# Second version of an eight-core decoder kernel: routing weights as rows from a scratch, taps from a scratch, sums closed in PSUM, other places for the work of layer 1

### What does this kernel compute?

```python
x = x + L0_attn(layernorm(x), Wq, Wk, Wv, Wo)                     # 16 heads, 4 KV heads, rotary, causal
x = x + L0_xattn(layernorm(x), k, fside_S2_0, ctx, ctx, 8)        # y = conv(v*x2, k) + skip*(v*x2); out = sum_i y*x1
# 16 experts of width 176, top 6 of 16, and a shared one of 352
x = x + L0_ffn(layernorm(x), ...)                                 # y += c_e * ((silu(x@W1+b1) * (x@W3+b3)) @ W2 + b2)
x = x + L1_attn(layernorm(x), W_q, W_kv, W_o)                     # FFT per head, l2-normalised, cumsum of the keys, inverse FFT
x = x + L1_xattn(ctx, ctx, layernorm(x), ssm_kernel, D, 8)        # y = conv(k*v, ssm_kernel) + D*(k*v); out = sum_i y*q
x = x + L1_ffn(layernorm(x), Wr, Wg, Wu, Wd)                      # 8 experts of 256, top 2
```

### What was edited?

Only part of it is told by its short name. It does the following:

- Routing: slots 0 to 2 keep the spreading matmul. For slots 3 to 10, SyncE stores the 16 rows of routing weights to a DRAM scratch once, and loads each of them back, repeated over the partitions of its unit, into an SBUF buffer (128 KB for each unit). The gated unit then lies in PSUM and the weights in SBUF. The table shrinks from 704 to 192 KB.
- Taps of layer 1: instead of one 2 MB load, the kernels (16 x 256) are loaded, D is added to their first tap on 16 partitions in one instruction, they are stored to a scratch, and loaded as shifted rows in two loads, 5 heads in attention 0 and 11 in convolution 0. The 16 VectorE instructions on the diagonals go. The context for the products is stored in reverse order of its channels, and a second copy in plain order is loaded for convolution 0.
- Sums: in convolution 0, attention 1 and convolution 1, TensorE adds x into the PSUM sum with an identity matmul; VectorE takes statistics and normalises straight from PSUM, ScalarE copies the sum to x, each batch row by itself.
- Attention 1: the inverse square roots, scaling, cumulative sum and turning run for each batch row by itself. Convolution 1 splits two of its products in halves, and gives one half to GpSimd.
- Heads and folds move: two heads run at the end of attention 0, heads 2 to 4 and the folds in convolution 0, 5 and 6 behind its last transposes, 7 to 9 in experts 0, 10 to 15 in attention 1, none in convolution 1.

```diff
+    def variance_of_sum(self, dve, b, total):
+        self.settle(dve, dve.bn_stats(self.stats[:, b, :], total))
+        self.settle(dve, dve.bn_aggr(self.mv[:, b, :], self.stats[:, b, :]))
+        dve.tensor_scalar(self.vare[:, b:b + 1], self.mv[:, b, 1:2], EPS, None, ALU.add).then_inc(self.var_done, 1)
+    def save_sum(self, act, k, b, total):
+        act.wait_ge(self.var_done, norm_of(k) * B + b + 1)
+        act.activation(self.x[:, b, :], total, ACT.Copy).then_inc(self.x_added, 1)
+    def normalise_sum(self, dve, k, b, total):
+        dve.wait_ge(self.x_added, (k - 1) * B + b + 1)
+        dve.wait_ge(self.rstd_done, norm_of(k) * B + b + 1)
+        dve.tensor_scalar(self.xn[:, b, :], total, self.mv[:, b, 0:1], self.rstd[:, b:b + 1],
+                          ALU.subtract, ALU.mult).then_inc(self.xn_done, 1)
...
+    def load_kernel(self, sp):
         dram = self.core.dram
-        sp.dma_start(self.taps[:, :, :], dram["taps1"]).then_inc(self.taps_loaded, 16)
-        sp.dma_start(self.dcol[:, :], bass.AP(dram["L1_xattn_D"].tensor, 0, [[0, P], [1, CH]])).then_inc(self.taps_loaded, 16)
+        sp.dma_start(self.delayed[:, P:P + D], dram["L1_xattn_ssm_kernel"]).then_inc(self.kernel_loaded, 16)
+        sp.dma_start(self.skip[:, :], dram["L1_xattn_D"].rearrange("(h a) -> h a", a=1)).then_inc(self.kernel_loaded, 16)
+    def zero_delay(self, pool):
+        pool.memset(self.delayed[:, 0:P], 0.0).then_inc(self.zeroed, 1)
+    def add_skip(self, dve):
+        dve.wait_ge(self.kernel_loaded, 32)
+        first = self.delayed[:, P:P + 1]
+        dve.tensor_tensor(first, first, self.skip[:, :], ALU.add).then_inc(self.skip_added, 1)
+    def store_kernel(self, sp):
+        sp.wait_ge(self.zeroed, 1)
+        sp.wait_ge(self.skip_added, 1)
+        sp.dma_start(self.core.dram["delayed1"], self.delayed[:, :]).then_inc(self.kernel_stored, 16)
+    FIRST_TAPS = 5
+    def load_taps(self, sp, heads):
+        rows = bass.AP(self.core.dram["delayed1"].tensor, heads.start * (P + D) + 1, [[1, P], [P + D, len(heads)], [1, D]])
+        sp.dma_start(self.taps[:, heads.start:heads.stop, :], rows).then_inc(self.taps_loaded, 16)
...
-    def add_skip(self, dve, heads):
-        for h in heads:
-            dve.wait_ge(self.taps_loaded, 32)
-            near = self.taps[:, h, 0:P]
-            dve.scalar_tensor_tensor(out=near, in0=self.core.ident[:, :], scalar=self.dcol[:, h:h + 1], in1=near,
-                                     op0=ALU.mult, op1=ALU.add).then_inc(self.skip_added, 1)
...
+    ORDER = ([("head", h) for h in range(0, 2)] + [("fold", f) for f in range(0, 4)] +
+             [("head", 2), ("fold", 4), ("head", 3), ("fold", 5)] + [("head", h) for h in range(4, CH)])
+    STEP = {what: k for k, what in enumerate(ORDER)}
...
+        ahead.load_kernel(sp)
         load_in(3)
         load_out(1)
         ring.load(sp, 0)
-        ahead.load_taps(sp)
+        ahead.store_kernel(sp)
+        ahead.load_first_taps(sp)
...
             if 2 <= m < M - 2:
                 project_out(m - 2)
+        fill(0)
         turn_probs(M - 2)
-        fill(0)
...
-        ahead.add_skip(dve, LATE_SKIPS)
...
+        ahead.load_last_taps(sp)
...
-        pe.wait_ge(o_done, CH)
-        for b in range(B):
+        for b in range(B):
+            pe.wait_ge(skip_added, b + 1)
+            pe.matmul(ps_n[b][:, 0:D], ident[:, :], x[:, b, :], start=True, stop=False, skip_group_check=True)
+            pe.wait_ge(o_done, CH)
             for c in range(DC):
-                last = pe.transpose(ps_n[b][:, c * P:(c + 1) * P], oT[:, c * B + b, :], ident[:, :])
+                last = pe.matmul(ps_n[b][:, c * P:(c + 1) * P], oT[:, c * B + b, :], ident[:, :], start=False, stop=c == DC - 1,
+                                 is_transpose=True, skip_group_check=True)
             last.then_inc(back_done, 1)
+        for b in range(B):
+            fill(3 + b)
...
+        for b in range(B):
+            core.save_sum(act, 2, b, ps_n[b][:, 0:D])
+            keep(3 + b)
...
-        dve.wait_ge(skip_added, 1)
-        core.norm_vector(dve, 2, lambda b: ps_n[b][:, 0:D], lambda b: dve.wait_ge(back_done, b + 1))
+        for b in range(B):
+            dve.wait_ge(back_done, b + 1)
+            core.variance_of_sum(dve, b, ps_n[b][:, 0:D])
+        for b in range(B):
+            core.normalise_sum(dve, 2, b, ps_n[b][:, 0:D])
...
+    def store_rows(self, sp, wholeT):
+        rows = wholeT[Layer0.whole:Layer0.whole + Layer0.experts, :]
+        sp.dma_start(self.core.dram["weight_rows"], rows).then_inc(self.rows_stored, 16)
+        sp.wait_ge(self.rows_stored, 16)
+    def load_rows(self, sp, spread, slot):
+        if slot >= Layer0.routed_slots:
+            return
+        k = slot - self.BY_MATMUL
+        rows = self.core.dram["weight_rows"].tensor
+        for c, lo, hi, expert in self.pieces(slot):
+            sp.dma_start(spread[lo:hi, NC * k + c, :], bass.AP(rows, expert * T, [[0, hi - lo], [1, T]])).then_inc(
+                self.rows_loaded[k], 16)
+    def rows_ready(self, dve, slot):
+        dve.wait_ge(self.rows_loaded[slot - self.BY_MATMUL], 16 * len(self.pieces(slot)))
...
-            if routed(slot):
+            if table16.by_matmul(slot):
...
-                gated = m if routed(slot) else h
+                gated = m[0:R, q, :] if table16.by_matmul(slot) else ps_c[q][0:R, 0:T] if routed(slot) else h[0:R, q, :]
                 if not routed(slot):
                     wait_from(dve, sig.h_lo, n - L - 1)
-                dve.scalar_tensor_tensor(out=gated[0:R, q, :], in0=ps_u(n, R), scalar=consts.bias[0:R, slot, 1, c:c + 1],
...
-            dve.wait_ge(sig.spread_done, n + 1)
             wait_from(dve, sig.h_lo, n - L - 1)
-            dve.tensor_tensor(h[0:R, q, :], m[0:R, q, :], ps_c[q][0:R, 0:T], ALU.mult).then_inc(sig.h_done, 1)
+            if table16.by_matmul(slot):
+                dve.wait_ge(sig.spread_done, n + 1)
+                gated, weights = m[0:R, q, :], ps_c[q][0:R, 0:T]
+            else:
+                table16.rows_ready(dve, slot)
+                gated, weights = ps_c[q][0:R, 0:T], spread[0:R, n - NC * table16.BY_MATMUL, :]
+            dve.tensor_tensor(h[0:R, q, :], gated, weights, ALU.mult).then_inc(sig.h_done, 1)
...
-            if cfg.biased and 2 <= n < 2 + CH - EARLY_SKIPS:
-                ahead.add_skip(dve, [EARLY_SKIPS + n - 2])
...
+            if cfg.biased:
+                if slot == 0:
+                    sp.wait_ge(sig.cellT_done, 2)
+                    table16.store_rows(sp, wholeT)
+                for ahead_of in range(2):
+                    table16.load_rows(sp, spread, table16.BY_MATMUL + 2 * slot + ahead_of)
...
+        def add_input(b):
+            pe.wait_ge(q_copied, b + 1)
+            for c in range(DC):
+                pe.matmul(ps_o[b][:, c * P:(c + 1) * P], xT[:, b, c * P:(c + 1) * P], ident[:, :], start=c == 0, stop=False,
+                          is_transpose=True, skip_group_check=True)
...
+        fill(0)
+        pe.wait_ge(ahead.raw_loaded, 16 * ahead.RAW_LOADS)
+        sum_values(0)
+        add_input(0)
+        fill(1)
+        turn(0)
+        fill(2)
+        sum_values(1)
+        add_input(1)
+        project_out(0)
+        turn(1)
+        project_out(1)
+        fill(3)
...
+        norms(0, KEYS)
+        norms(0, QUERIES)
+        invert(0)
+        scale_values(0)
+        norms(1, KEYS)
+        norms(1, QUERIES)
+        multiply(0)
+        invert(1)
+        scale_values(1)
+        multiply(1)
+        for b in range(B):
+            dve.wait_ge(out_done, b + 1)
+            core.variance_of_sum(dve, b, ps_o[b][:, 0:D])
+        for b in range(B):
+            core.normalise_sum(dve, phase + 1, b, ps_o[b][:, 0:D])
...
+    FIRST_HALF, SECOND_HALF, BOTH = range(0, CW // 2), range(CW // 2, CW), range(0, CW)
+    ON_VECTOR = ((0, 0, FIRST_HALF), (0, 0, SECOND_HALF), (0, 1, BOTH), (1, 1, FIRST_HALF))
+    ON_GPSIMD = ((1, 0, BOTH), (1, 1, SECOND_HALF))
+    BACK = ((0, 0, FIRST_HALF), (0, 0, SECOND_HALF), (1, 0, BOTH), (0, 1, BOTH), (1, 1, FIRST_HALF), (1, 1, SECOND_HALF))
...
+        def take_input(b):
+            pe.wait_ge(core.x_added, (phase - 1) * B + b + 1)
+            pe.matmul(ps_o[b][:, 0:D], ident[:, :], x[:, b, :], start=True, stop=False, skip_group_check=True)
...
-EARLY_SKIPS = 8
-SKIPS_AT, LATE_SKIPS = {5: (0, 1), 6: (2, 3, 4, 5)}, (6, 7)
-END_ATTENTION0 = Place((0, 3), folds=range(0, 2))
-AT_CONV0 = Place((4, 5), folds=range(2, 4))
-IN_CONV0 = (Place((4, 5), folds=range(4, 5)), Place((4, 5), folds=range(5, 6), heads=range(0, 2)),
-            Place((4, 5), heads=range(2, 3)))
-AT_EXPERTS0 = Place((4, 5), heads=range(3, 6))
-IN_EXPERTS0 = (Place((4, 5)), Place((4, 5), heads=range(6, 7)), Place((4, 5)), Place((4, 5)),
-               Place((4, 5), heads=range(7, 8)))
-IN_ATTENTION1 = (Place((4, 5), heads=range(8, 9)), Place((7, 5)), Place((7, 5), heads=range(9, 13)),
```

(135 more changed lines are left out.)

197 lines of the change are left out of this document (86 added, 111 removed).

### Where does the old version spend its time?

The page is one execution under the profiler, slowest core; times in us unless marked ns, Lnnn a source line. Parts: engine busy times, 40 slices in busy tenths (PEclk is TensorE's granted clock), DMA queues, the critical chain, the costliest instruction groups (busy, mean ns, idle before and its releaser), DMA issues.

```text
span 219.4 us, 4498 instructions; the slowest of 8 cores (217.2 to 219.4 us)
## 1 busy us (share of the span) xinstructions
PE 204.6 (93%) x1501; PEld 189.5 (86%) x1501; DVE 159.7 (73%) x414; ACT 127.3 (58%) x314; POOL 140.2 (64%) x155
## 2 busy tenths in 40 slices
PE   7798899999898997999999999998988899999994
PEld 6587699999777996998999999997966899999993
DVE  2696978788865797536999988985558865666833
ACT  2448858778785702628675677765664076556530
POOL 2015997989785794938788886764076265665721
PEclk9999999999999999699999999999999998888888
DMA  5984699889505600170455445562104004440001
GB/s 102 298 293 140 203 301 295 255 233 253 185 4 153 173 0 0 31 242 18 152 199 207 165 143 176 207 193 99 51 0 146 0 9 137 145 143 3 0 0 49
DMA packets 12262, 29.65 MB, mean 135 GB/s; under 512 B 2256, under 2 KB 5200, under 8 KB 11984
## 3 DMA queue, kind: packets, MB, share of 16 engines
q1 hardware_dynamic: 12240, 29.37, 42.9%
HBM read 29.10 MB, written 0.26 MB: 134 GB/s over the span
## 4 chain that ended last, share of the span: by engine, by line
PE 71%; DVE 17%; issue 4%; ACT 2%; DMA 2%; POOL 1%; SPq 0%; DVEq 0%; POOLq 0%; ACTq 0%
PE bank L122 16%; PE bank L123 15%; PE bank L124 15%; DVE c_oT L1147 3%; DMA a_w_raw<-in_L_attn_in 2%; PE bank L648 2%; PE bank L678 2%; PE bank L646 2%; PE bank L1792 2%; PE bank L645 2%; PE bank L1632 2%; PE bank L686 1%; PE bank L671 1%; PE bank L1329 1%; DVE stats L212 1%
## 5 line engine op out<-in xcount | busy, mean ns | idle before, releaser
L138 POOL TENSOR_TENSOR f_h_l<-f_h,f_h_h 128x256 fp32r<-128x256 f32 x39 | 31.6, 810 | 29.8 <-ACT f_h_h L134 29.8
L122 PE MATMUL bank<-f_xT_h,in_h 128*128 128x256 f32 (+1 forms) x164 | 48.3, 295 | 0.0
L123 PE MATMUL bank<-f_xT_l,in_h 128*128 128x256 f32 (+1 forms) x164 | 48.0, 293 | 0.0
L124 PE MATMUL bank<-f_xT_h,in_l 128*128 128x256 f32 (+1 forms) x164 | 48.0, 293 | 0.0
L138 POOL TENSOR_TENSOR in_l<-in_raw,in_h 128x512 fp32r<-128x512 f32 x26 | 34.5, 1330 | 2.1 <-DVE xn L224 1.4
L122 PEld LDWEIGHTS bank<-f_xT_h,in_h 128*128 128x128 f32 (+1 forms) x164 | 33.2, 202 | 0.0
L123 PEld LDWEIGHTS bank<-f_xT_l,in_h 128*128 128x128 f32 (+1 forms) x164 | 33.1, 202 | 0.0
L124 PEld LDWEIGHTS bank<-f_xT_h,in_l 128*128 128x128 f32 (+1 forms) x164 | 33.0, 201 | 0.0
L134 ACT ACTIVATE in_h<-in_raw 128x1024 fp32r<-128x1024 f32 x21 | 22.2, 1056 | 16.1 <-PE bank L124 16.1
L122 PE MATMUL bank<-out_h,f_h_h 128*128 128x256 f32 (+1 forms) x82 | 26.0, 317 | 1.1 <-issue 0.8
L123 PE MATMUL bank<-out_l,f_h_h 128*128 128x256 f32 (+1 forms) x82 | 23.7, 289 | 0.0
(11 more groups left out here) (220 smaller groups left out, 579.7 us busy)
## 6 DMA issues: line engine op xcount, KB each, us to landing
in_raw<-in_L_in SPq DMA_DIRECT2D x21, 512.0 KB, 3.8
out_raw<-in_L_out SPq DMA_DIRECT2D x21, 256.0 KB, 4.1
taps_sb<-in_taps SPq DMA_DIRECT2D x2, 2048.0 KB, 11.9
a_w_raw<-in_L_attn_in SPq DMA_DIRECT2D x3, 768.0 KB, 6.5
a_wo_raw<-in_L_attn_out SPq DMA_DIRECT2D x4, 512.0 KB, 4.7
a_w_raw<-in_L_attn_in SPq DMA_DIRECT2D x3, 256.0 KB, 5.6
picked<-in_pick SPq DMA_DIRECT2D x1, 704.0 KB, 13.5
x<-in_x SPq DMA_DIRECT2D x1, 256.0 KB, 2.8
```

Of the source, the lines that this page charges most:

```text
L122: pe.matmul(out, lh, rh, start=start, stop=False, **more)
L123: pe.matmul(out, lh, rl, start=False, stop=False, **more)
L124: return pe.matmul(out, ll, rh, start=False, stop=stop, **more)
L138: return eng.tensor_tensor(dst, src, hi.bitcast(F32), ALU.subtract)
```

### How fast was the old version?

| | before |
|---|---|
| time, median of 3 | 221.09 us (221.07 to 221.12) |
| profiled execution | 221.4 us, span 219.4 us on its slowest core (others 217.2 to 217.9) |
| TensorE busy | 204.6 us (93%), 1501 matmuls |
| VectorE busy | 159.7 us (73%) |
| ScalarE busy | 127.3 us (58%) |
| GpSimd busy | 140.2 us (64%) |
| chain that ended last | TensorE 71%, VectorE 17%, issue 4%, ScalarE 2%, DMA 2%, GpSimd 1% |
| DMA | 29.65 MB, 135 GB/s mean |

### What happened to the run time?

Change in run time: +1.9%.

| | before | after |
|---|---|---|
| time of the executions compared | 221.08 us median beside the change; 219.7 to 221.5 us in all others of this document but one of 235.9 | 224.53 and 225.51 us |
| ratio to before | | 1.0192, 95% interval 1.0111 to 1.0273 |
| profiled execution | 221.4 us, spans 217.2 to 219.4 | 225.51 us, spans 216.1 to 223.7 |
| TensorE busy, matmuls | 204.6 us, 1501 | 202.9 us, 1491 |
| DMA | 29.65 MB, 12262 packets | 31.53 MB, 16918 packets |

The kernel became slower by 1.9%. Two further executions had one die at a lower clock for long (243 us) and are left out of the ratio.

What follows compares the result with a forecast made beforehand. TensorE was taken to bound most of the kernel, and a chain through VectorE and GpSimd between stages. 1.9 + 1.7 + 1.6 + 0.6 + 0.6 - 0.6 = 5.8 us, so 221.1 becomes 215.3 us, between 212.3 and 218.3.

Steps and rivals of the forecast that it cites:

- The step that failed: Experts 0: rows of the removed spreading matmuls come by DMA, 2 MB at DMA share 0.45, with no new wait expected.
- the other side: Row loads or taps delay expert weights behind them on SyncE, or the clock falls: about 222 us; chance of slower 0.07.
- The spreading matmuls: Experts 0: 16 of 22 go, each taking 0.12 us of the chain, a gain of 1.9 us.
- The taps: Additions to the taps, 0.8 us each, leave VectorE; four were 1.53 us of the chain; gain 0.6 us.
- The sums in PSUM: Additions to x leave the chain: 0.9 us at convolution 0's end, 0.4 us at each of two later norms; 1.7 us.
- 0.8 us for the norms: Norms behind attention 1 and convolution 1: additions to x go, 0.4 us gained at each.
- 1.6 for attention 1: Attention 1: two heads (1.3 us) move earlier and VectorE's chain is overlapped by batch row; 1.6 us of 16.
- 0.6 for convolution 1: Convolution 1 starts its transposes half a product sooner, a gain of 0.6 us.
- The 0.6 us set against all gains: Cost of identity matmuls bringing x into PSUM, partly on the path, and of ScalarE's copies: 0.6 us.
- The clock: Experts 1: the clock, already 0.84, might fall further with a busier TensorE, eating the gain; time about 222 us.

### Why was the prediction wrong?

**The step that failed: that the rows come by DMA in a stage whose DMA share is 0.45, and so bring no new wait.** The prediction had the time fall from 221.1 to 215.3 us; it rose to 224.5 to 225.5 us. The cause is the loads that replace the 16 spreading matmuls. Without them, and with all else of the change, the kernel took 215.6 to 218.3 us, 0.989 of before; with them 1.019. They bring 2 MB in 26 loads in 1 KB packets, issued by SyncE in four blocks, each in front of the next expert weights. A mean share over 63 us says nothing about such a burst: from 97 to 125 us the DMA share of core 0 went from 0.50 to 0.81, weight loads took 7.95 and 12.29 us instead of 4.1, ScalarE waited 14.6 us for them, TensorE 8.1 us for ScalarE and 1.4 us more in gaps that the profile puts down to nobody. On six of eight cores it came back at half the clock, for 3.4 or 6.8 us; on core 0 that is some 2.3 us more, an estimate from a step of 0.21 instead of 0.12 us for 26 matmuls. Experts 0 grew from 63.2 to between 65.8 and 73.2 us, by the core.

**The burst alone is not enough, and the address alone is not either.** Up to 128 partitions read the same 1 KB. With as many loads of the same size from a table of 128 different rows (the weights are then not those of the routing) the time was 0.988 of before; with the reads of one address kept, but one slot's rows instead of two between weight loads, 0.981 (216.1 us); with both 0.973 (214.4 us). Either mend takes away most of the loss. The prediction named loads that delay expert weights as the other side, at 222 us, but gave slower a chance of only 0.07; it looked at the bytes, and not at what stands in front of what in SyncE's order nor at what is read. What makes reads of one address slow no record here shows, nor whether it is the address or that the source is a scratch written just before. Late issue alone does not explain the delay: with the table of 128 rows the first weight load behind the rows was issued as late as in the change (100.4 us, 95.2 before), and experts 0 of that core lasted 63.1 us instead of 73.2. How much it adds is open.

**The spreading matmuls were worth 1.4 us, not 1.9.** Where the rows hold up nothing (different addresses, one slot at a time), experts 0 lasted 61.1 us against 62.5 with all matmuls. The step, 16 matmuls of 0.12 us each, was right in kind and 0.5 us too large.

**The taps: 0.6 us of gain forecast, none came.** The 16 additions on VectorE did go, four of them 1.53 us on the chain of waits. But the one that replaces them, 16 x 1 elements, took 1.53 us itself and stood on the chain too, since with two inputs in SBUF it waited for GpSimd's sum. In attention 0 the change reached the normalisation behind it 1.0 us later than before (68.29 against 67.26 us on core 0). At 53 us it was already 0.8 us behind (53.54 against 52.74); the two heads put in after that took up what the four removed additions gave, and a little more. With one input the instruction took 0.20 us. The Trainium skill (SBUF — State Buffer, "SBUF: two separate sides") calls the pair of ports that VectorE and GpSimd share "an **exclusive lock**, not a bandwidth split", taken by a VectorE instruction with two SBUF inputs against a GpSimd instruction that reads SBUF; the trace agrees, with both ends 0.01 us apart. I had counted instructions of VectorE that go, and none that comes.

**The sums in PSUM: 1.7 us forecast, far less came.** In convolution 0 the lost microsecond of attention 0 was won back: experts 0 starts at 86.5 instead of 86.9 us, 1.4 us better by this stage. But attention 1 and convolution 1 together went from 23.7 to 23.0 us, where 0.8 us for the norms, 1.6 for attention 1 and 0.6 for convolution 1, 3.0 in all, were forecast. Attention 1 became 0.3 us shorter (15.3 to 15.0) and convolution 1 0.4 us (7.5 to 7.2). In convolution 1 TensorE's transposes now follow a GpSimd product of 1.97 us on the chain, where they followed a VectorE product of 1.23 us before. Work was taken off VectorE's chain and the next engine's stood there. The 0.6 us set against all gains, for the identity matmuls and copies, was not measured by itself.

In attention 1 something else stood in the way, which I had not counted: a VectorE instruction on the chain, with two inputs in SBUF, now ran beside GpSimd's splitting of weights and ended with it (core 0; after: VectorE twice, for the first and the second batch row, and GpSimd; then before, where GpSimd stood still):

```profile
164.89 0.94 DVE L1865 SCALAR_TENSOR_TENSOR a_scratch<-a_rn,a_norm 128x32 f32<-128x32 f32 x1
...
168.84 0.19 DVE L1865 SCALAR_TENSOR_TENSOR a_scratch<-a_rn,a_norm 128x32 f32<-128x32 f32 x1
```

```profile
164.50 1.28 POOL L138 TENSOR_TENSOR in_l<-in_raw,in_h 128x512 fp32r<-128x512 f32 x1
```

```profile
157.37 0.23 DVE L1717 SCALAR_TENSOR_TENSOR a_scratch<-a_rn,a_norm 128x64 f32<-128x64 f32 x1
```

The two ends are 0.05 us apart, and 0.75 us is nearly half of the 1.6 forecast for this stage. No run took it apart.

**The clock went the other way.** I feared that a busier TensorE would push the clock of experts 1 below 0.84. It rose to 1.00: experts 1 lasted 37.4 instead of 40.7 us, 3.3 us that the prediction did not have and without which the change would look worse still. What raised it is not shown. It also flatters the best kernel here. With both mends it took 214.4 us, close to the 215.3 forecast, but that is luck: on cores whose mean clock was 0.997 or more, the spans were 213.6 to 215.2 us before and 211.1 to 212.7 with both mends, about 3 us less, and 5.8 were forecast.

### What carries over to other kernels?

Before a load is put in for a matmul that costs 0.12 us, look at what the same issuing engine sends behind it and at the DMA share in that very stretch, not at the stage's mean. Send such loads in small parts between the loads that someone waits for, and do not let many partitions read one address in a burst if it can be had otherwise. A removed instruction is worth what the next engine in the chain allows: list for each stage who would end it next. Where GpSimd works beside it, give a small VectorE instruction one SBUF input; and when work moves, look at which instructions with two now run beside GpSimd. Last, compare stages and cores at the same granted clock before a gain is put down to a change.

### What did the runs show of the hardware?

- The granted clock of experts 1. In the profiled execution of the kernel before, it is 0.81 on all eight cores from 183 to 185 us on, between the two levels of 0.5 and 1.0. On core 0 a window of 23 us that begins 2 us before that holds 177 matmuls, and one in the kernel after 196 (before and after):

```profile
181.00:204.00 23.00, 23.00 (x177) 23.00 (x176) 15.43 (x27) 13.75 (x30) 15.27 (x16) 0.83 0.21 74
```

```profile
187.00:210.00 23.00, 23.00 (x196) 23.00 (x195) 16.61 (x40) 15.85 (x33) 14.36 (x16) 1.00 0.32 104
```

  The Trainium skill (TensorE: Matmul & The Clock Gate, Part 1) knows 13/16 of the clock as a third state and has it take the whole die. The value agrees. The reach does not: without rows, four executions had a die with two cores at a mean clock of 0.97 over the span, the mean of a core that falls to it in experts 1, while its other two were at 0.99 or more. In the executions with rows one slot at a time or for four slots only no core had 0.97; without rows, pairs of cores did in seven of eight. What TensorE's pauses in experts 0 have to do with it was not tested.
- Reads of one address by many partitions: the same 1 KB packets, median 46 ns, had 2.6% over 500 ns with one address and 0.7 to 1.2% with different ones.
- A VectorE instruction on 16 elements lasted 1.53 us with two inputs in SBUF and 0.20 us with one, under the same GpSimd instruction. One on 128 x 32 elements with two inputs lasted 0.94 us beside GpSimd and 0.19 us without it.
